# Four attention layers: layer 1 normalises its outputs in place of its probabilities and rounds its scores' operands, and GpSimd adds exponentials in pairs in layers 0 and 1

## What was changed

In layer 1 the probabilities are no longer multiplied by the inverse sums: TensorE turns the exponentials themselves, the inverse sums of a batch are widened to 8 columns a head by ScalarE, turned by TensorE (`recs`), copied by ScalarE, and VectorE multiplies the batch's outputs by them (`kept`), where ScalarE copied these outputs before. Layer 1's queries and keys are split into a rounded part and a rest, the scores become three float32r passes, and the two halves of the heads take three banks so that eight heads lie in one stretch; one maximum still covers all heads, through a strided view. The sums of squares come from transposes of x and ScalarE's accumulating Square, in place of products with ones. In layers 0 and 1 GpSimd adds the 77 exponentials of a head in 38 pairs and copies the last one (`half`), and VectorE adds up 39 numbers a head in place of 77. All four tables of order are new.

```diff
+IN_PAIRS = (0, NORMED)
...
+NORMED_HALF = HK // 2
+NORMED_AT = (0, 3 * 512 - NORMED_HALF)
...
+        lows = lent("lows", [P, BATCH, NCHUNK, C], F32R)
+        group_lows = lows[:, :, NCHUNK // 2:].rearrange("p b c n -> p b (c n)")[:, :, 0:2 * GK]
...
+        rec_of_head = sb("rec_of_head", [P, 2, TPB, HEADS])
+        rec_normed = sb("rec_normed", [P, TPB, HEADS, NORMED_HDIM])
+        pairs = sb("pairs", [P, HEADS, KEYS // 2 + 1])
...
-                    pe.wait_ge(s_act, BY_ACT["newx", l - 1, b, 0])
+                    pe.wait_ge(s_dve, BY_DVE["newx", l - 1, b, 0])
                     pe.wait_ge(s_blocks, 1)
+                    pe.wait_ge(s_lows, b + 1)
                 pe.wait_ge(s_shift, 2 * (l * TILES + t))
-
-                for step, (half, at, n) in enumerate(((0, 512, 104), (1, 1024, 208), (0, 0, 512), (1, 616, 408))):
+                cols = slice(j * P, (j + 1) * P)
+                keys, low_keys = group_keys[place(b) // 2][:, place(b) % 2], group_lows[:, b]
+
+
+                passes = ((xT_hi, keys), (xT_hi, low_keys), (xT_lo, keys))
+                rest_of_half = 2 * GK - 512
+
+                def product(half, step, bank, to, at, n):
                     rows = slice(HDIM * half, HDIM * half + HDIM)
-                    keys = group_keys[place(b) // 2][rows, place(b) % 2, at - 2 * GK * half:at - 2 * GK * half + n]
-                    if step == 3:
-                        pe.wait_ge(s_first, t + 1)
-                    mm = nc.tensor.matmul(ps[:, at // 512, at % 512:at % 512 + n], queries[rows, b, j * P:(j + 1) * P],
-                                          keys, start=True, stop=True)
-                    if step == 0:
-                        mm.then_inc(s_first, 1)
+                    x_, keys_ = passes[step]
+                    return nc.tensor.matmul(ps[:, bank, to:to + n], x_[rows, b, cols], keys_[rows, at:at + n],
+                                            start=(step == 0), stop=(step == 2))
+
+                product(0, 0, 1, 0, 512, rest_of_half)
+                product(1, 0, 2, 0, rest_of_half, 512)
+                product(0, 1, 1, 0, 512, rest_of_half)
+                product(0, 2, 1, 0, 512, rest_of_half).then_inc(s_first, 1)
+                product(0, 0, 0, 0, 0, 512)
+                product(1, 1, 2, 0, rest_of_half, 512)
+                product(0, 1, 0, 0, 0, 512)
+                product(1, 2, 2, 0, rest_of_half, 512)
+                product(0, 2, 0, 0, 0, 512).then_inc(s_half_scores, 1)
+                pe.wait_ge(s_first, t + 1)
+                for step in range(3):
+                    mm = product(1, step, 1, 512 - rest_of_half, 0, rest_of_half)
                 mm.then_inc(s_scores, 1)
...
-                    pe.wait_ge(s_prob, l * TILES + t + 1)
+                    if l == NORMED:
+                        pe.wait_ge(s_exp, l * TILES + t + 1)
+                    else:
+                        pe.wait_ge(s_prob, nth("sum", l, t) - (TILES if l > NORMED else 0))
...
+            def turn_inverses(l, b):
+
+                bank = take("recs", l, b)
+                pe.wait_ge(s_wide, b + 1)
+                for j in range(TPB):
+                    mm = nc.tensor.transpose(ps[:, bank, j * P:(j + 1) * P], rec_normed[:, j].rearrange("p h d -> p (h d)"),
+                                             ident_sb)
+                mm.then_inc(s_full, 1)
+
             def project(l, b):
                 bank = take("proj", l, b)
                 pe.wait_ge(s_kept, b + 1)
-                nc.tensor.matmul(ps[:, bank], wo_normed, group_out[:, b], start=True, stop=True).then_inc(s_full, 1)
+                nc.tensor.matmul(ps[:, bank], wo_normed, group_out[:, b % 2], start=True, stop=True).then_inc(s_full, 1)
...
+                pe.wait_ge(s_resid, nth("residual", l - 1, g))
                 for j in range(TPB):
-                    mm = nc.tensor.matmul(ps[:, bank, j:j + 1], xsq[:, j * P:(j + 1) * P], ones[:], start=True, stop=True)
+                    mm = nc.tensor.transpose(ps[:, bank, j * C:(j + 1) * C], xT[:, g, j * P:(j + 1) * P], ident_sb)
...
                 if l == NORMED - 1:
-                    if g >= 1:
-                        act.wait_ge(s_full, FULL["sums", NORMED, g - 1, 0])
-                    nc.scalar.activation(xsq, xT[:, g], ACT.Square).then_inc(s_xsq, 1)
                     bank = slot_banks("newx", l, g)
                     act.wait_ge(s_full, FULL["newx", l, g, 0])
-                    nc.scalar.copy(queries[:, g], ps[:, bank]).then_inc(s_act, 1)
+                    nc.scalar.copy(xT_hi[:, g], ps[:, bank]).then_inc(s_act, 1)
                     return
                 nc.scalar.copy(xT_hi[:, g], xT[:, g]).then_inc(s_xhi, 1)
 
-            def group_outputs(l, n):
-                b = n // 3
-                act.wait_ge(s_group, b + 1)
-                nc.scalar.copy(group_out[:, b], ps[:, OUT_BANK]).then_inc(s_kept, 1)
-
-            def keep_sums(l, g):
+            def widen_inverses(l, b):
+                act.wait_ge(s_rec, nth("sum", l, TPB * b + TPB - 1))
+                if b >= 1:
+                    act.wait_ge(s_full, FULL["recs", l, b - 1, 0])
+                wide = rec_of_head[:, b % 2].unsqueeze(3).to_broadcast([P, TPB, HEADS, NORMED_HDIM])
+                nc.scalar.copy(rec_normed[:], wide).then_inc(s_wide, 1)
+
+            def keep_inverses(l, b):
+                bank = slot_banks("recs", l, b)
+                act.wait_ge(s_full, FULL["recs", l, b, 0])
+                if b >= 2:
+                    act.wait_ge(s_full, FULL["proj", l, b - 2, 0])
+                nc.scalar.copy(group_out[:, b % 2], ps[:, bank]).then_inc(s_act, 1)
+
+            def sum_squares(l, g):
                 bank = slot_banks("sums", l, g)
                 act.wait_ge(s_full, FULL["sums", l, g, 0])
-                nc.scalar.copy(sumsq[:, TPB * g:TPB * (g + 1)], ps[:, bank, 0:TPB]).then_inc(s_act, 1)
+                for j in range(TPB):
+                    last = nc.scalar.activation(ps[:, bank, j * C:(j + 1) * C], ps[:, bank, j * C:(j + 1) * C], ACT.Square,
+                                                accum_out=sumsq[:, TPB * g + j:TPB * g + j + 1])
+                last.then_inc(s_act, 1)
...
+                if l == NORMED:
+                    nc.vector.tensor_tensor(key_lows, ps[:, bank, 0:BK], key_copies.bitcast(F32), ALU.subtract).then_inc(s_dve, 1)
+                    return
...
+            def split_queries(l, b):
+                bank = slot_banks("newx", l, b)
+                dve.wait_ge(s_act, BY_ACT["newx", l, b, 0])
+                nc.vector.tensor_tensor(xT_lo[:, b], ps[:, bank], xT_hi[:, b].bitcast(F32), ALU.subtract).then_inc(s_dve, 1)
...
-                nc.vector.tensor_reduce(mx[:, t % RING], by_heads, AX.X, ALU.max).then_inc(s_max, 1)
+                halves = [by_heads[:, 0:FIRST_HEADS], by_heads[:, FIRST_HEADS:]]
+                if l == NORMED:
+                    dve.wait_ge(s_half_scores, t + 1)
+                    halves = [by_head(score_banks[:, at:at + NORMED_HALF]) for at in NORMED_AT]
+                    by_heads = bass.AP(score_banks.tensor, score_banks.offset, [
+                        score_banks.ap[0], (NORMED_AT[1], 2), (KEYS, HEADS // 2), (1, KEYS)])
+                    to = mx[:, t % RING].rearrange("p (a h) -> p a h", a=2)
+                else:
+                    to = mx[:, t % RING]
+                nc.vector.tensor_reduce(to, by_heads, AX.X, ALU.max).then_inc(s_max, 1)
...
-                for heads in (slice(0, FIRST_HEADS), slice(FIRST_HEADS, HEADS)):
+                first = HEADS // 2 if l == NORMED else FIRST_HEADS
+                for scores_, heads in zip(halves, (slice(0, first), slice(first, HEADS))):
                     number = heads.stop - heads.start
-                    nc.vector.tensor_tensor(by_head(prob[:, t % RING])[:, heads], by_heads[:, heads],
+                    nc.vector.tensor_tensor(by_head(prob[:, t % RING])[:, heads], scores_,
                                             mx[:, t % RING, heads].unsqueeze(2).to_broadcast([P, number, KEYS]), ALU.subtract
                                             ).then_inc(s_shift, 1)
...
             def denominators(l, t):
                 n = l * TILES + t
                 dve.wait_ge(s_exp, n + 1)
-                nc.vector.tensor_reduce(tot[:, t % RING], by_head(prob[:, t % RING]), AX.X, ALU.add).then_inc(s_sum, 1)
+                numbers, to = by_head(prob[:, t % RING]), rec[:, t % RING]
+                if l in IN_PAIRS:
+                    dve.wait_ge(s_pairs, n + 1)
+                    numbers = pairs[:]
+                if l == NORMED:
+                    to = rec_of_head[:, t // TPB % 2, t % TPB]
+                    if t >= 2 * TPB and t % TPB == 0:
+
+                        dve.wait_ge(s_wide, t // TPB - 1)
+                nc.vector.tensor_reduce(tot[:, t % RING], numbers, AX.X, ALU.add).then_inc(s_sum, 1)
                 dve.wait_ge(s_sum, n + 1)
```

(140 more changed lines are left out.)

85 lines of the change are left out of this document (11 added, 74 removed).

## What the kernel has to compute

```python
# layers 0, 2, 3                                   (Wq 128x1024, Wk and Wv 256x1024, Wo 1024x128)
logits = einsum('bhqd,bhkd->bhqk', x @ Wq, ctx @ Wk) * 64 ** -0.5 + col_bias   # marked keys are suppressed
x = merge(softmax(logits) @ (ctx @ Wv)) @ Wo + bo + x

# layer 1                                          (wq 128x128, wk and wv 256x32, wo 128x128)
xn = x * rsqrt(mean(x * x) + 1e-5) * norm_w
scores = einsum('btgrd,bsgd->bgrts', xn @ wq, ctx @ wk) / sqrt(8)
x = x + einsum('bgrts,bsgd->btgrd', softmax(scores), ctx @ wv) @ wo
return x
```

## The kernel as it stood

| | before |
|---|---|
| time, median of 3 runs | 410.51 us |
| profiled execution | 410.2 us, span 408.3 us |
| PE busy | 398.1 us (97%) |
| DVE busy | 349.8 us (86%) |
| ACT busy | 249.3 us (61%) |
| POOL busy | 218.0 us (53%) |
| granted TensorE clock | 1.00 |

### Its profile

How to read it: one execution, slowest core, us unless ns; L and a number is a source line. 1 busy time by engine, 2 the same in 40 slices (tenths; PEclk the granted TensorE clock), 3 DMA queues, 4 the chain that set the end, 5 groups by cost and what they waited for, 6 DMA issues and landing times.

```text
span 408.3 us, 7101 instructions
## 1 busy us (share of the span) xinstructions
PE 398.1 (97%) x2830; PEld 303.4 (74%) x2830; DVE 349.8 (86%) x451; ACT 249.3 (61%) x402; POOL 218.0 (53%) x177
## 2 busy tenths in 40 slices
PE   8999999999999999999999999999999999999997
PEld 5777866767565556674987867876589859999997
DVE  6769999999898999987999999998778878889760
ACT  4856765655365768676786847655647646743342
POOL 0545697444645459706767547460839516434640
DMA  7421110000000000022220010101110000000000
GB/s 266 153 67 40 54 51 2 0 2 1 0 2 0 2 0 2 26 53 53 77 53 2 21 33 2 51 2 52 34 45 0 3 0 3 14 13 14 26 14 27
DMA packets 8680, 12.85 MB, mean 31 GB/s; under 512 B 942, under 2 KB 3451, under 8 KB 8648
## 3 DMA queue, kind: packets, MB, share of 16 engines
q1 hardware_dynamic: 8472, 12.02, 9.9%
q10 hardware_dynamic: 176, 0.39, 0.3%
HBM read 11.35 MB, written 1.05 MB: 30 GB/s over the span
## 4 chain that ended last, share of the span: by engine, by line
PE 88%; DVE 8%; ACT 3%; issue 1%; DVEq 0%
PE ps L619 20%; PE ps L670 16%; PE ps L630 16%; PE ps L690 9%; PE ps L496 8%; PE ps L598 4%; PE ps L574 3%; PE ps L522 3%; DVE mx L935 2%; DVE prob L945 2%; PE ps L648 2%; PE ps L540 1%; DVE tot L952 1%; PE ps L432 1%; ACT pT L789 1%; PE ps L655 1%
## 5 line engine op out<-in xcount | busy, mean ns | idle before, releaser
L945 DVE TENSOR_TENSOR prob<-ps,mx 128x539 f32<-128x539 f32 (+1 forms) x128 | 96.3, 794 | 6.7 <-PE ps L630 0.4
L789 ACT COPY pT<-ps 128x512 f32<-128x512 f32 x128 | 68.8, 590 | 44.5 <-PE ps L630 43.3
L935 DVE TENSOR_REDUCE mx<-ps 128x16 f32<-128x1232 f32 x64 | 92.2, 1440 | 3.5 <-PE ps L598 1.8
L1062 POOL TENSOR_TENSOR prob<-prob,rec 128x1024 f32<-128x1024 f32 x48 | 91.7, 1910 | 0.0
L952 DVE TENSOR_REDUCE tot<-prob 128x16 f32<-128x1232 f32 x64 | 91.1, 1424 | 0.1
L1060 POOL TENSOR_TENSOR rest<-prob,rec 128x208 f32<-128x208 f32 x48 | 26.4, 551 | 109.6 <-DVE rec L954 104.4
L670 PE MATMUL ps<-pT,vw 128*128 128x512 f32 (+1 forms) x160 | 75.5, 597 | 0.0
L630 PEld LDWEIGHTS ps<-vectors_sb,prob 128*128 128x128 f32 (+1 forms) x544 | 60.7, 140 | 18.0 <-issue 14.0
L630 PE MATMUL ps<-vectors_sb,prob 128*128 128x128 f32 (+1 forms) x544 | 71.5, 274 | 1.2 <-ACT pT L789 0.6
L805 ACT ACTIVATE prob<-prob 128x1232 f32<-128x1232 f32 x48 | 59.5, 1242 | 16.7 <-DVE prob L945 16.7
L619 PE MATMUL ps<-m_hi,xT_hi 128*128 128x512 f32 x144 | 57.1, 396 | 1.0 <-DVE prob L945 1.0
(11 more groups left out here) (113 smaller groups left out, 569.8 us busy)
## 6 DMA issues: line engine op xcount, KB each, us to landing
w_sb<-in_w SPq DMA_DIRECT2D x36, 256.0 KB, 2.7
xT<-in_x SPq DMA_DIRECT2D x4, 256.0 KB, 5.8
out_x<-out_sb SPq DMA_DIRECT2D x7, 128.0 KB, 1.8
ctx_sb<-in_ctx ACTq DMA_DIRECT2D x1, 308.0 KB
w_sb<-in_w SPq DMA_DIRECT2D x2, 128.0 KB, 2.1
vectors_sb<-in_vectors SPq DMA_DIRECT2D x1, 205.5 KB, 4.7
out_x<-out_sb SPq DMA_DIRECT2D x2, 64.0 KB, 1.5
pT<-in_ranks ACTq DMA_DIRECT2D x1, 70.1 KB
```

Of the source, the lines that this page charges most:

```text
L789: last = nc.scalar.copy(to[:, 4 * i:4 * i + 4], ps[:, bank + i].rearrange("p (c n) -> p c n", n=P))
L935: nc.vector.tensor_reduce(mx[:, t % RING], by_heads, AX.X, ALU.max).then_inc(s_max, 1)
L945: nc.vector.tensor_tensor(by_head(prob[:, t % RING])[:, heads], by_heads[:, heads], mx[:, t % RING, heads].unsqueeze(2).to_broadcast([P, n ...
L1062: nc.gpsimd.tensor_tensor(middle, middle, by_two.to_broadcast([P, PAIRS, 2, HALF]), ALU.mult).then_inc(s_prob, 1)
```

## Measured

Change in run time: -0.45%.

The changed kernel took 408.78 us (median of 6 runs, 408.36 to 409.14) beside 410.73 us before on the same chips: ratio 0.9955, 95% interval 0.9945 to 0.9964. It is 1.9 us faster, in the range and in the direction forecast, with about a third of the 6 us that were forecast. The profiled execution has a span of 406.9 us, against 408.3.

The account below looks back on a forecast made before the run. TensorE and VectorE were taken to bound layers 0 and 1 together; 2 us from TensorE's idle time plus 4 us from shorter scores gave 6 us, so 404.5 us, range 400 to 409.5 us.

Parts of the forecast that it names:

- TensorE's own work is what counts: Layers 0 and 1: TensorE is as full as VectorE, so little of VectorE's 22 us relief reaches the end.
- Scores fall from 1.40 to 1.15 us, 4 us: Layer 1: rounded passes shorten a tile's scores on TensorE by 0.25 us in 16 tiles, 4 us saved.
- Transposes for inverses and squares are about even: TensorE: transposes for inverses and squares replace the products with ones, at about equal cost.
- Idle time of TensorE gives 2 us: Stretches 32 to 60 and 137 to 160 us: 2.3 and at most 0.7 us idle, say 2 us gained together.
- relief of 0.7 us a tile: Layers 0 and 1: VectorE's sums over 39 numbers, not 77, free some 0.7 us in 32 tiles, 22 us.
- The danger that I named: Layer 0: pairs fill GpSimd (29 of 28 us), which sets the pace; about 414 us, chance of slower 0.14.

## Looking back

### Why the prediction had the sign and not the size

**The main cause.** TensorE's shorter scores in layer 1 made the kernel 1.9 us faster. Two parts of them were measured. The new places of the score pieces, put alone into the kernel before, took it from 410.39 to 409.21 us (ratio 0.9973, 1.1 us). The rounded passes, taken out of the changed kernel, left it at 409.75 us (ratio 0.9976 in place of 0.9955), about 0.9 us slower. Together that is 2.0 us. The rest of the change, which is pairs, inverses on the outputs, squares, the making of the rests and new orders, is all that lies between the kernel before with the new places and the changed kernel without the rounded passes (ratios 0.9973 and 0.9976): it comes to nothing within the intervals.

Part of it is luck. I had forecast 6 us, 4 from the rounded passes and 2 from TensorE's idle time. About half of what came was brought by the new places, which the change has for another purpose (eight heads in one stretch) and which I had booked at nothing.

**"TensorE's own work is what counts": right.** Halving VectorE's sums in layers 0 and 1 of the kernel before, 20 us of VectorE's time, left it at 410.35 us beside 410.39. VectorE only waited 17 us longer for TensorE. TensorE's busy share is 97% of the span before and after, so the share does not show the saving. The Trainium skill, "Perfetto Trace Analysis", section Identifying the Most-Contended Engine, says that matmul busy time is not a good measure of how close TensorE is to its limit. This trace agrees, by a little: the busy time fell from 398.1 to 396.3 us, by 1.8 us, while the distances between starts show 2.3 us less work in the steps that the change touched.

**"Scores fall from 1.40 to 1.15 us, 4 us": a mis-sized term.** They fell to 1.22 us, which is 2.9 us in 16 tiles. I took the gain for one of the rounded passes, by columns a microsecond. A row of shorter passes had given 1.24 us; what I then took off for longer passes, 0.09 us, did not come. Float32 in the new places takes 1.27 us. So 0.13 of the 0.18 us are the places: before, the last instruction of a tile's scores starts 0.97 us in and has 408 columns; in the new places it starts 1.06 us in and has 104. There, three rounded passes beat one float32 product by 0.05 us only.

**"Transposes for inverses and squares are about even": off by 0.6 us.** The squares fell from 3.6 to 2.1 us, and the turned inverses take 2.1. TensorE's net saving was therefore 2.3 us and not 4.

**"Idle time of TensorE gives 2 us": the step that failed.** It only moved. From the first maximum of layer 0 to the last, TensorE's idle time fell from 3.2 to 1.9 us; from there to the last maximum of layer 1 it rose from 0.8 to 2.2 us; over the whole span it rose from 10.2 to 10.6 us. So this term brought nothing. What layer 0 gave needs pairs and new order together: VectorE's last maximum of layer 0 starts at 100.35 us in the changed kernel and at 102.07 in the kernel before, but at 102.19 in the changed kernel without pairs, and at 102.21 in the kernel before with VectorE's sums halved.

Layer 1 took it back. For it the change gives VectorE 5.3 us of queries and outputs, and a tile's loop of scores, maximum, subtraction and the next tile's scores takes some 4.5 us, which TensorE's other work did not fill in some tiles. With layer 1's maxima taken over 39 of a head's 77 keys, 0.7 us shorter each, the changed kernel took 408.08 us, some 1.1 us better, so the loop is part of it. With layer 1's sums taken over 8 of a head's 39 numbers, 0.5 us shorter each but outside the loop, it took 409.16 us, the same ratio as the changed kernel, so VectorE's amount of work is not. The other part was not settled: three waits in layer 1, 1.4 us in all, name ScalarE (copies that free a PSUM bank, and values copied just before their use). They stand unchanged with the shorter maxima, and no kernel was run with less work for ScalarE.

**The pairs: not a gain, but the payment.** I had booked them as relief of 0.7 us a tile, of which little reaches the end. Taking them out of the changed kernel costs 4.8 us (414.05 us). VectorE, with 0.63 us a tile more, then splits layer 2's keys too late, and TensorE stands still for 1.6 us at once; its idle time up to layer 3 is 3.3 us longer in all. So the relief is worth nothing in the kernel before, and is needed in the changed one. Whether VectorE's new work or the new order makes it needed was not separated; in layer 0, where VectorE without pairs is busy for only 0.6 us more than in the kernel before, the last maximum comes 1.8 us later without them.

**The danger that I named, GpSimd filled by the pairs in layer 0 (414 us), did not come.** From 32 to 60 us it was busy for 22.78 of 28 us, because the new order moved layer 1's key blocks (4.5 us) and two of three splits of x (2.5 us) out of that stretch, in which the pairs took 7.5 us.

### What to carry to other kernels

When two engines are full in the same stretch, relief of one may show nothing, as here, where 20 us taken from VectorE alone bought 0.3 us (0.7 at the interval's end): try it by leaving work out (here half of each sum) before building it, and count the saved time of the other from start to start, not by busy time. A change that moves work onto the relieved engine has to be priced as a whole, since one part pays for another, and taking a part out of the finished kernel then overstates what it brings alone. Look at the lengths and the order of the pieces of a product before its number format: here they were worth 0.13 us a tile, and the format 0.05.

### What the runs showed that I had not expected

- Two halves of 64 rows, each 512 and 104 columns in float32, take 1.27 us where 104, 208, 512 and 408 columns, as many in sum, take 1.40 us.
- In the changed kernel without pairs one standstill of TensorE of 1.6 us, in a stretch of 2 us in which it was busy for 0.69, was followed by a granted clock of 0.79, 0.50 and 0.86 in the next three stretches of 2 us. Eight products of outputs took 1.41 us there against 1.00 us in the changed kernel. The Trainium skill, "TensorE: Matmul & The Clock Gate", section What's actually happening, has two levels of the clock, 1.2 and 2.4 GHz; the 0.50 of the stretch in the middle agrees with the lower one. In two of the four runs the mean clock was 0.996 and the kernel took 0.7 us longer than in the other two, with 1.000: a wait at the wrong place can thus cost twice, but two of four runs lost no clock.
- GpSimd's sum of two strided halves of 608 elements takes 1.28 us, against 2.25 us for a product of 1,232, and copying 16 single elements 0.22 us more.
